# One routed expert block, 16 samples on one core: projection in two halves, three stages one block later, another order at the start

**Profiler page.** How to read it: one execution, slowest core, us unless ns; L and a number is a source line. 1 busy time by engine, 2 the same in 40 slices (tenths; PEclk the granted TensorE clock), 3 DMA queues, 4 the chain that set the end, 5 groups by cost and what they waited for, 6 DMA issues and landing times.

```text
span 712.2 us, 10942 instructions
## 1 busy us (share of the span) xinstructions
PE 659.5 (93%) x3944; PEld 335.9 (47%) x3944; DVE 493.8 (69%) x804; ACT 562.4 (79%) x593; POOL 341.0 (48%) x324
## 2 busy tenths in 40 slices
PE   4569999999999999999999999999999999999997
PEld 3334445454544544455454444545445454544443
DVE  1768576877767677776768777676886767677333
ACT  1176878788887888978788897878889787888884
POOL 1314545456463545646354563635456364535452
PEclk9799999999999999999999999999999999999999
DMA  8249796978959698795959769585986959295930
GB/s 202 77 140 224 192 213 125 213 139 195 194 121 198 123 205 164 166 208 133 209 120 211 152 153 214 129 203 125 214 164 140 216 129 208 64 219 121 205 84 16
DMA packets 40055, 116.23 MB, mean 163 GB/s; under 512 B 5954, under 2 KB 26818, under 8 KB 35906
## 3 DMA queue, kind: packets, MB, share of 16 engines
q1 hardware_dynamic: 40002, 115.53, 73.6%
HBM read 100.83 MB, written 14.68 MB: 162 GB/s over the span
## 4 chain that ended last, share of the span: by engine, by line
PE 59%; DVE 20%; ACT 9%; DMA 6%; issue 5%; SPq 1%; POOL 1%; DVEq 0%; POOLq 0%
PE psum L738 23%; PE psum L746 22%; ACT hid L399 7%; DVE wout L560 6%; PE psum L671 4%; PE psum L700 4%; DMA wb<-route_scratch 3%; PE psum L754 3%; DVE t_s L495 2%; ACT ynT L379 2%; PE psum L684 2%; DVE t_one L483 2%; DVE t_s L477 2%; DVE stats L435 1%; DVE y L428 1%
## 5 line engine op out<-in xcount | busy, mean ns | idle before, releaser
L399 ACT ACTIVATE hid<-psum,b_s 128x1024 f32<-128x1024 f32 x512 | 533.2, 1122 | 112.2 <-PE psum L738 112.2
L738 PE MATMUL psum<-parts,w_s 128*128 128x512 f32 x1024 | 315.4, 430 | 7.4 <-ACT hid L399 3.9
L560 DVE SCALAR_TENSOR_TENSOR wout<-psum,b_s,wb 128x512 f32<-128x512 f32 x256 | 189.2, 749 | 112.6 <-PE psum L746 93.5
L746 PE MATMUL psum<-hid,w_s 128*32 128x512 f32 x2048 | 253.3, 603 | 11.2 <-DVE y L428 5.7
L738 PEld LDWEIGHTS psum<-parts,w_s 128*128 128x128 f32 x1024 | 176.8, 189 | 142.6 <-ACT hid L399 75.6
L344 POOL TENSOR_TENSOR total<-total,wout 128x512 f32<-128x512 f32 x126 | 170.0, 1371 | 121.1 <-DVE wout L560 121.1
L341 POOL TENSOR_TENSOR total<-wout 128x512 f32<-128x512 f32 x64 | 80.9, 1284 | 115.9 <-DVE wout L560 115.8
L746 PEld LDWEIGHTS psum<-hid,w_s 128*32 128x32 f32 x2048 | 49.9, 109 | 144.4 <-issue 56.1
L324 POOL TENSOR_TENSOR lo<-hT,hi 128x256 fp32r<-128x256 f32 x32 | 23.0, 738 | 72.9 <-ACT hi L387 72.9
L671 PE MATMUL psum<-ynT,wm_s 128*128 128x256 f32 x128 | 35.2, 401 | 6.0 <-DVE y L428 4.4
L310 POOL TENSOR_TENSOR xb<-xin,pf 128x256 f32<-128x256 f32 x32 | 27.2, 870 | 15.0 <-DMA xin<-in_x 15.0
(11 more groups left out here) (57 smaller groups left out, 422.9 us busy)
## 6 DMA issues: line engine op xcount, KB each, us to landing
wb<-route_scratch SPq DMA_DIRECT2D x124, 512.0 KB, 9.4
parts<-parts_scratch SPq DMA_DIRECT2D x64, 256.0 KB, 8.1
xT<-in_xt SPq DMA_DIRECT2D x16, 256.0 KB, 13.1
pf<-in_prof SPq DMA_DIRECT2D x16, 256.0 KB, 12.7
xin<-in_x SPq DMA_DIRECT2D x16, 256.0 KB, 13.4
parts_scratch<-hi SPq DMA_DIRECT2D x32, 128.0 KB
parts_scratch<-lo SPq DMA_DIRECT2D x32, 128.0 KB
out_rows<-fin SPq DMA_DIRECT2D x15, 256.0 KB, 12.2
```

Of the source, the lines that this page charges most:

```text
L399: nc.scalar.activation(hid[k % 2][:, j], hidden_banks(n), ACT.Gelu, bias=b1_s[:, e:e + 1]).then_inc(gelu_done, 1)
L560: nc.vector.scalar_tensor_tensor(out=wout[:, g, cols], in0=single[h], scalar=b2_s[:, g:g + 1], in1=wb[c][:, g, cols], op0=ALU.add, op1=ALU ...
L738: last = nc.tensor.matmul(hidden_banks(n)[:, cols], w1_s[:, e], parts[c][:, cols], start=True, stop=True)
L746: last = nc.tensor.matmul(single[h][HD * j:HD * (j + 1)], w2_s[:, GROUPS * j + k % GROUPS], hid[k % 2][:, j, h * HALF:(h + 1) * HALF], sta ...
```

**Old kernel.**

| what | before |
|---|---|
| median of 3 runs | 712.73 us (712.63 to 713.74) |
| the profiled execution's own time | 713.94 us |
| its span in the profile | 712.2 us |
| TensorE matmuls busy | 659.5 us, 93% |
| VectorE busy | 493.8 us, 69% |
| ScalarE busy | 562.4 us, 79% |
| GpSimd busy | 341.0 us, 48% |
| first hidden layer on TensorE begins at | 37.60 us |
| residual adds of two samples in a row begin at | 300.73 and 342.45 us, 41.72 us apart |

**Task.**

```python
def ffn(x, Wm, bm, expert_emb, W1, b1, W2, b2, Wo, bo):   # 16 samples x 256 tokens x 256, 8 heads of 32, 16 experts
    h = x @ Wm + bm
    t = h.reshape(bs * L_ * H, HD)
    w = softmax(t @ expert_emb)
    topw, topi = top_k(w, 2)
    hmid = gelu(einsum('td,edi->tei', t, W1) + b1)
    eo = einsum('tei,eio->teo', hmid, W2) + b2
    sel = take_along_axis(eo, topi[:, :, None], axis=1)
    comb = (sel * topw[:, :, None]).sum(axis=1)
    return comb.reshape(bs, L_, d) @ Wo + bo

# cond: z = relu(x @ Wd[p] + bd[p]); y = x + z @ Wu[p] + bu[p]; layernorm(y) * g[p] + b[p], p the sample's profile
out = x + ffn(cond(x, profile_ids), ...)
```

**Change tried.** The projection runs in two halves, one in block 2 and one in block 3; turn, heads0 and heads1 each run one block later, in blocks 4, 5 and 6, and the high and low parts in block 7 instead of block 6. The logits stay in block 7. The route is transposed on bank 0 at the end of block 5, and mix(p, 0) goes from block 5 to block 6. The scaling after the turn goes from ScalarE to VectorE for samples 2 and on. In block 1 the aggregation of the statistics comes behind the weighting. The choice's steps are in another order and dealt otherwise. At the start ScalarE makes the high part of w1 and keeps sample 1's heads, sample 0's parts are made and stored by chunk, its 19 choice steps run in one stretch, and x of sample 1 is loaded earlier.

```diff
-EARLY = {0: "down", 1: "up", 2: "project", 3: "turn", 4: "heads0", 5: "heads1", 6: "route", 7: "logits"}
-AHEAD = {"down": 2, "up": 2, "turn": 2, "heads0": 2, "heads1": 2, "route": 1, "logits": 2, "project": -1}
-DRAINS = {"down": 1, "up": 1, "turn": 2, "heads0": 1, "heads1": 1, "route": 1, "logits": 1, "project": 1, "mix": 1, "experts": 1}
-LATE = {1: (-1, 1), 5: (0, 0)}
-CHOSEN_IN = {0: (0, 6), 1: (6, 9), 2: (9, 11), 3: (11, 13), 4: (13, 17), 5: (17, 19)}
+EARLY = {0: "down", 1: "up", 2: "project0", 3: "project1", 4: "turn", 5: "heads0", 6: "heads1", 7: "logits"}
+AHEAD = {"down": 2, "up": 2, "turn": 2, "heads0": 2, "heads1": 2, "logits": 2, "project0": -1, "project1": -1}
+DRAINS = {"down": 1, "up": 1, "turn": 2, "heads0": 1, "heads1": 1, "route": 1, "logits": 1, "project0": 1, "project1": 1, "mix": 1, "experts": 1}
+LATE = {1: ("mix", -1, 1), 5: ("route", 1), 6: ("mix", 0, 0)}
+CHOSEN_IN = {0: (0, 6), 2: (7, 10), 3: (10, 12), 4: (12, 14), 5: (14, 19)}
...
             def store_parts(s):
-                sp.wait_ge(hi_ready, s + 1)
+                sp.wait_ge(hi_ready, s)
                 for c in range(CC):
                     sp.dma_start(parts_d[s, c, 0].rearrange("d a t -> a d t"), hi[s % 2][:, c].bitcast(F32)).then_inc(parts_stored[s % 2][c], 16)
                 for c in range(CC):
                     sp.wait_ge(lo_ready, 2 * s + c + 1)
                     sp.dma_start(parts_d[s, c, 1].rearrange("d a t -> a d t"), lo[s % 2][:, c].bitcast(F32)).then_inc(parts_stored[s % 2][c], 16)
+
+            def store_first_parts():
+                for c in range(CC):
+                    sp.wait_ge(first_hi_ready, c + 1)
+                    sp.dma_start(parts_d[0, c, 0].rearrange("d a t -> a d t"), hi[0][:, c].bitcast(F32)).then_inc(parts_stored[0][c], 16)
+                    sp.wait_ge(lo_ready, c + 1)
+                    sp.dma_start(parts_d[0, c, 1].rearrange("d a t -> a d t"), lo[0][:, c].bitcast(F32)).then_inc(parts_stored[0][c], 16)
...
             load_profile(1)
+            load_x(1)
             sp.dma_start(emb_s[:], emb).then_inc(emb_loaded, 16)
             for q in range(HPT):
                 sp.dma_start(w1_raw[HD * q:HD * (q + 1)], w1).then_inc(w1_loaded, 16)
-            load_x(1)
             for dst, src in ((b1_s, b1), (w2_s, w2), (b2_s, b2), (wo_s, wo), (bo_s, bo), (sel_s, sel), (rank_s, rank)):
                 sp.dma_start(dst[:], src).then_inc(tail_consts, 16)
-            store_parts(0)
+            store_first_parts()
...
+            def first_high_parts():
+                for c in range(CC):
+                    b = where[(f"heads{c}", 0)]
+                    act.wait_ge(single_drained[b], drained[(f"heads{c}", 0)])
+                    nc.scalar.activation(hi[0][:, c], hT[0][:, c], ACT.Identity).then_inc(first_hi_ready, 1)
+
+            def keep_heads_1():
+                for o in range(CC):
+                    b = where[(f"heads{o}", 1)]
+                    act.wait_ge(single_filled[b], filled[(f"heads{o}", 1)])
+                    nc.scalar.activation(hT[1][:, o], single[b][:, 0:TOK], ACT.Identity, bias=bm_s[:, o:o + 1]).then_inc(single_drained[b], 1)
+
+            def high_w1():
+                act.wait_ge(w1_loaded, 16 * HPT)
+                nc.scalar.activation(w1_s[:], w1_raw, ACT.Identity).then_inc(w1_high, 1)
...
             rectify(1)
             scale_ynT(0)
-            high_parts(0)
+            high_w1()
+            first_high_parts()
+            scale_ynT(1)
             half_angle(0)
-            scale_ynT(1)
+            keep_heads_1()
...
-                        if j == 1 and g == 3 and real(p + 2):
-                            scale_ynT(p + 2)
-                        if j == 1 and g == 6 and real(p + 2):
...
+            def scale_ynT(s):
+                dve.wait_ge(single_filled[1], filled[("turn", s)])
+                for c in range(CC):
+                    nc.vector.tensor_scalar(ynT[:, c], single[1][:, c * TOK:(c + 1) * TOK], pf[s % TRING][:, LG + c:LG + c + 1],
+                                            pf[s % TRING][:, LB + c:LB + c + 1], ALU.mult, ALU.add).then_inc(single_drained[1], 1)
...
                 if n == 6:
+                    dve.wait_ge(tanh_ready, s + 1)
+                    last = v.tensor_scalar(e_den[:], th[s % 2][:], -1.0, 1.0, ALU.mult, ALU.add)
+                if n == 7:
                     after(5)
                     last = v.tensor_tensor(t_s[:], t_q[:], rank_s[:], ALU.mult)
-                if n == 7:
+                if n == 8:
                     after(6)
+                    last = v.reciprocal(e_den[:], e_den[:])
+                if n == 9:
+                    after(7)
                     last = v.tensor_reduce(t_m[:], by_head(t_s), AX_X, ALU.max)
-                if n == 8:
-                    after(7)
+                if n == 10:
+                    after(9)
                     last = v.tensor_tensor(by_head(t_two), by_head(t_s), wide(t_m), ALU.is_equal)
-                if n == 9:
-                    after(8)
-                    last = v.tensor_tensor(t_two[:], t_one[:], t_two[:], ALU.add)
-                if n == 10:
-                    dve.wait_ge(tanh_ready, s + 1)
-                    last = v.tensor_scalar(e_den[:], th[s % 2][:], -1.0, 1.0, ALU.mult, ALU.add)
                 if n == 11:
                     after(10)
-                    last = v.reciprocal(e_den[:], e_den[:])
+                    last = v.tensor_tensor(t_two[:], t_one[:], t_two[:], ALU.add)
                 if n == 12:
-                    after(11)
+                    after(8)
...
-            def split_w1():
-                dve.wait_ge(w1_loaded, 16 * HPT)
-                nc.vector.tensor_copy(w1_s[:], w1_raw).then_inc(w1_high, 1)
+                nc.vector.tensor_copy(routeT[:], single[b][:, 0:TOK]).then_inc(single_drained[b], 1)
+
+            def low_w1(part):
                 dve.wait_ge(w1_high, 1)
-                nc.vector.tensor_tensor(w1_s[P // 2:P], w1_raw[P // 2:P], w1_s[P // 2:P].bitcast(F32), ALU.subtract).then_inc(w1_split, 1)
+                es = slice(part * EXPERTS // 2, (part + 1) * EXPERTS // 2)
+                nc.vector.tensor_tensor(w1_s[P // 2:P, es], w1_raw[P // 2:P, es], w1_s[P // 2:P, es].bitcast(F32), ALU.subtract).then_inc(w1_split, 1)
...
+            def finish(s, t):
+                dve.wait_ge(single_filled[1], filled[(f"project{t}", s)])
+                if t == 0:
+                    dve.wait_ge(xres_biased, 2 * s + 2)
+                    at_least(dve, out_stored, 16 * (s - 1))
+                nc.vector.tensor_tensor(fin[s % 2][:, t], single[1][:, 0:D], xin[s % XRING][:, t], ALU.add).then_inc(single_drained[1], 1)
...
             statistics(0)
+            aggregate(0)
             normalise(0)
-            split_w1()
             residual(1)
             statistics(1)
+            aggregate(1)
             keep_heads(0, 0)
+            low_w1(0)
             keep_heads(0, 1)
             normalise(1)
+            low_w1(1)
             logit_differences(0)
-            for n in range(7):
-                choose_two(0, n)
-            keep_heads(1, 0)
-            keep_heads(1, 1)
-            for n in range(7, 11):
+            for n in range(CHOOSE):
                 choose_two(0, n)
             logit_differences(1)
-            for n in range(11, CHOOSE):
-                choose_two(0, n)
             for p in range(SAMPLES + 1):
                 for g in range(BLOCKS):
                     k = BLOCKS * p + g
                     if k == 1:
                         keep_route(0)
-                    if g - 1 in LATE and real(p + LATE[g - 1][0]) and p < SAMPLES:
-                        keep_mixed(p + LATE[g - 1][0], LATE[g - 1][1])
+                    if g == 2 and real(p - 1) and p < SAMPLES:
+                        keep_mixed(p - 1, 1)
+                    if g == 7 and real(p):
+                        keep_mixed(p, 0)
+                    if g == 6 and real(p + 1):
+                        keep_route(p + 1)
+                    if g == 3 and real(p + 2):
+                        normalise(p + 2)
                     if real(p + 1) and g in CHOSEN_IN:
-                        first, end = CHOSEN_IN[g]
-                        for n in range(first, end):
+                        for n in range(*CHOSEN_IN[g]):
                             choose_two(p + 1, n)
                     if g == 1 and real(p + 2):
                         residual(p + 2)
                         statistics(p + 2)
-                    if g == 2 and real(p + 2):
-                        normalise(p + 2)
-                    if g == 2 and real(p - 1) and p < SAMPLES:
-                        finish(p - 1)
-                    if g in (4, 5) and real(p + 2):
-                        keep_heads(p + 2, g - 4)
-                    if g == 6 and real(p + 1):
-                        keep_route(p + 1)
+                    if g in (2, 3) and real(p - 1) and p < SAMPLES:
```

(92 more changed lines are left out.)

**After the run.** The edit saved 2.6% of the run time.

The kernel after the change takes 693.69 us (median of 4 runs, 692.52 to 695.17) against 713.01 us: the medians lie 19.3 us apart, and the ratio on record is 0.9737, with a 95% interval of 0.9718 to 0.9755. The forecast was 707.0 us with a range from 697.0 to 716.0.

A forecast was written before the change was run, and what follows sets the result against it. The prediction took TensorE to set the pace in the steady part, where gains and new waits came to about nothing per sample; the start gave 712.7 - 6 = 707 us. Predicted 707.0 us, range 697.0 to 716.0.

The forecast's parts named there:

- The gain in block 1: In block 1, TensorE's waits for the residual add and the weighting lose about 1.1 us a sample, the turn's drain 0.2 us.
- the place of the steps: In block 1, the choice steps were said to stand behind the weighting, so about 1.1 us a sample goes.
- the new waits: In blocks 2 and 5, VectorE has more ahead of a drain: 0.5 and 0.9 us of new waiting for bank 1.
- the reciprocal ahead of the first half of the finish: In block 2, the 1.74 us reciprocal runs ahead of finish's first half: 0.5 us of new waiting for bank 1.
- five steps ahead of the heads' copy: In block 5, five steps with the 1.63 us route product delay the copy: 0.9 us of new waiting for bank 1.
- The start: Before the steady part, parts and route each come about 6 us earlier, all on the path: minus 6 us, once.

**Why the forecast was too high.**

**The main cause.** VectorE's order in block 1, the block of a sample that has its residual add. Before, three choice steps stood ahead of the add and the aggregation of the statistics ahead of the weighting, so TensorE waited 0.43 us for bank 1 and 0.71 us for bank 0 in every sample. That order changed alone in the old kernel took it from 712.9 to 696.0 us. Put back in the new kernel, with the choice's steps dealt to match, it took that to 708.9 us; a new wait of 0.40 us a sample for the scaling after the turn is part of this. The three steps carry most of it: moved alone in the old kernel they gave 699.5 us, the aggregation alone 711.1 us.

**The gain in block 1 was priced rightly.** The forecast took about 1.1 us a sample for the two waits and 0.2 us for a third one, for the scaling after the turn. From 100 to 600 us these came to 15.9 us before, 1.3 us a sample, and in the kernel after all three are gone. Only the place of the steps was told wrongly: one of them (`e_den`) goes behind the weighting of block 1, the three that had stood ahead of the add go to blocks 2 and 3.

**The step that failed: the new waits.** The forecast held against this gain 0.5 us for the reciprocal ahead of the first half of the finish in block 2, and 0.9 us for five steps ahead of the heads' copy in block 5, "about nothing per sample" in all. Measured, they are 0.0 and 0.30 us, so that of the 1.3 us about 1.0 us a sample is left: a sample takes 1.05 us less (41.73 to 40.68 us), where the forecast had about nothing. Over the 12 samples from sample 3 (counted from 0) to sample 15 this is 12.6 us, nearly the whole miss of 13.3 us. One block 2 and one block 5 of the kernel after:

```profile
333.20 0.24 DVE L466 BATCH_NORM_AGGREGATE mv<-stats 128x2 f32<-128x6 f32 x2
333.35 0.26 DVE L529 TENSOR_SCALAR e_den<-th 128x256 f32<-128x256 f32 x1
...
333.53 0.42 DVE L599 COPY mixT<-psum 128x256 f32<-128x256 f32 x1
...
333.86 0.42 DVE L532 TENSOR_TENSOR t_s<-t_q,rank_s 128x256 f32<-128x256 f32 x1
...
334.19 1.75 DVE L535 RECIPROCAL e_den<-e_den 128x256 f32<-128x256 f32 x1
...
336.05 1.92 PE L785 MATMUL psum<-hid,w_s 128*32 128x512 f32 x16
336.13 0.41 DVE L606 TENSOR_TENSOR fin<-psum,xin 128x256 f32<-128x256 f32 x1
```

```profile
307.88 0.59 DVE L553 TENSOR_TENSOR prob<-e_q 128x256 f32<-128x256 f32 x1
...
309.93 1.07 DVE L567 TENSOR_TENSOR route<-t_q,t_rz 128x256 f32<-128x256 f32 x1
...
310.85 0.45 DVE L485 TENSOR_SCALAR hT<-psum,bm_s 128x256 f32<-128x256 f32 x1
...
311.35 1.06 PE L785 MATMUL psum<-hid,w_s 128*32 128x512 f32 x8 [0.30 <-DVE hT L485]
```

In block 2 the finish ends at 336.54 us, while the experts on bank 0 still run, so bank 1 is free before TensorE wants it; the experts' 16 matmuls go through without a gap. VectorE also loses less time ahead of it than the durations say. Instructions that don't need each other start here before the one in front has ended: from the aggregation's start to the reciprocal's is 0.99 us, where the durations of the five instructions ahead of it (the aggregation is two) add to 1.34 us. The changed order of the steps helps here, as it puts the reciprocal between steps of the other chain: it starts 0.33 us after a step that takes 0.42 us. In block 5 the steps are quicker in their new place than the kernel before showed them: the route product took 1.63 us and takes 1.10 us, prob 1.39 and now 0.58 us. In the blocks looked at GpSimd is adding when prob begins in both kernels, but its sum has 1.10 us to run before and 0.31 us after.

**The start fits in part by luck.** The forecast had 6 us for an earlier start, all on the path. The first weighting did come 6.17 us sooner, and at the residual add of sample 3 the kernel after is 5.92 us ahead. But the new start is only a part of that: with the old start put back the new kernel is still 2.73 us ahead there, and loses 4.5 us by the medians (698.2 us), 3.2 us by the spans of one execution each. By the ratios on record it would be 5.6 us, so how far the 6 us were too large stays open.

**What the rest of the change is worth.** Between the old kernel with the new order in block 1 (696.0 us, 40.51 us a sample) and the new kernel with the old start (698.2 us, 40.69 us a sample) lie the halves, the moved stages, the route on the other bank, the scaling on VectorE and the new step order. Together they don't shorten a sample; by the traces they lengthen it by 0.18 us (the intervals of the two ratios, 0.9741 to 0.9801 and 0.9788 to 0.9842, overlap a little). The projection's halves are needed inside the new layout: made whole again there, with block 3 left empty, the kernel took 6.9 us more (700.6 us). The parts were not tried one by one, nor the new start with the old layout and the new order in block 1.

**What to carry to other kernels.**

Where single buffers are passed between engines that each run a list in order, look first at what stands in the list ahead of the instruction that frees the buffer; moving three small instructions out of its way took 13.3 us here (712.8 to 699.5 us), where the rest of the new layout shows no gain. Price a new wait from the slack in the timeline, from when the buffer is wanted to when it is freed, and not from the sum of mean durations: means taken beside another engine's work don't hold in another place, and independent instructions overlap. A block that is emptied of work on one engine is no gain where that engine then waits for another: here TensorE waited 0.28 us in it for ScalarE, which has 4.13 us of Gelu a block.

**What the runs showed of the hardware.**

How long some of VectorE's small steps take depends on what GpSimd does beside them. These are means of VectorE's groups from 100 to 600 us (busy us, mean ns, idle). In the kernel before:

```profile
L519 DVE TENSOR_TENSOR prob<-e_q 128x256 f32<-128x256 f32 x12 | 16.6, 1386 | 0.4
L495 DVE TENSOR_TENSOR t_s<-t_q,rank_s 128x256 f32<-128x256 f32 x12 | 12.9, 1075 | 0.0
L516 DVE TENSOR_TENSOR e_q<-e_q 128x256 f32<-128x256 f32 x12 | 5.8, 486 | 0.0
L443 DVE TENSOR_SCALAR yn<-y,mv,rstd 128x256 f32<-128x256 f32 x24 | 8.8, 409 | 0.0
```

In the kernel after:

```profile
L471 DVE TENSOR_SCALAR yn<-y,mv,rstd 128x256 f32<-128x256 f32 x24 | 25.2, 1090 | 0.0
L550 DVE TENSOR_TENSOR e_q<-e_q 128x256 f32<-128x256 f32 x13 | 18.1, 1394 | 0.5
L553 DVE TENSOR_TENSOR prob<-e_q 128x256 f32<-128x256 f32 x13 | 7.6, 583 | 0.0
L532 DVE TENSOR_TENSOR t_s<-t_q,rank_s 128x256 f32<-128x256 f32 x12 | 5.0, 417 | 0.0
```

The slow time moved with the place, not with the operation: e_q and yn became slow, prob and t_s quick. A slow e_q and GpSimd's sums beside it, in the kernel after:

```profile
302.12 2.72 POOL L354 TENSOR_TENSOR total<-total,wout 128x512 f32<-128x512 f32 x2 [2.12 <-DVE wout L594]
...
303.72 1.39 DVE L550 TENSOR_TENSOR e_q<-e_q 128x256 f32<-128x256 f32 x1
```

It ends at 305.11 us, 0.27 us after GpSimd's last sum at 304.84 us, as if it had been held until that sum was over. The quick prob of the same kernel meets a sum too, but a shorter rest of one: the sum runs from 306.90 to 308.19 us, prob begins at 307.88 us and ends at 308.47 us, 0.28 us after it. Not every instruction of GpSimd does this: t_s at 333.86 us took its 0.42 us while GpSimd raised 128x2 values to a power (333.79 us, 0.70 us). The Trainium skill's GPSIMD Engine Reference, section Specifications, says that GpSimd shares its SBUF interfaces with VectorE and contends with VectorE instructions that have two SBUF inputs or run in a 2-port mode. The times above agree for e_q, prob and t_s beside GpSimd's sums, as they have two SBUF inputs; of yn no run shows the mode. The weighting, which reads one input from PSUM, stays at 749 ns in both kernels.
